# Weighted sums that wait for one bank's division, and an image's first local sum in a buffer of its own

## The chip, the core and the metric

The kernel runs on one core of one Trainium2 chip. Its engines are TensorE (PE in the profile: matmuls, and PEld for the weight loads), VectorE (DVE), ScalarE (ACT), GpSimd (POOL) and SyncE (SP, which here only starts DMAs). TensorE writes its results to PSUM, eight banks of 128 x 512 floats; everything else lies in SBUF. The metric is the device time of one execution in microseconds (us), lower is better.

## The reference

Eight images of 128 channels and 64 x 64 pixels go through two residual blocks. The first one is the long one: a group norm, then two branches that are added. One branch is attention inside windows of 8 x 8 pixels (64 tokens, 16 heads of 8 channels), averaged over rows and columns; the other is a 1x1 convolution followed by three dilated 3x3 convolutions (`local`). The sum goes through an 8x8 depthwise convolution and a 1x1 convolution.

```python
dots = jnp.einsum('whid,whjd->whij', q, k) * d ** (-0.5)
attn = jax.nn.softmax(dots + bias[None], axis=-1)
out = jnp.einsum('whij,whjd->whid', attn, v)          # weighted sums, 64 windows x 16 heads
...
out = ax + ay + local                                  # pooled attention + local branch: "the sums"
out = conv2d(out, w_dw, pad=3, groups=C)               # depthwise 8x8
out = bn(conv2d(out, w_pw), bn_proj)
...
x = x + L0_conv(_gn(x), ...)
x = x + L1_conv(_gn(x), w)                             # second block: 3x3 convolution, int4 weights
```

## The kernel before

The program has three stages. The first (to about 1760 us) computes attention and the local branch for all eight images and stores "the sums" in DRAM; the second does the depthwise convolution for all images, channel by channel; the third does the 1x1 convolution, the second group norm and the 3x3 convolution. The change lies in the first stage.

The first stage goes image by image (`first(b, ...)` on every engine; image 0 and image 7 are written out, images 1 to 6 are a loop). An image has eight **rows** `n` of eight windows, and a row has four **steps** `st`, each of which handles two of the eight units `u` (a unit is two heads for all eight windows of the row). Nothing schedules the work: each engine has its own list, in the order in which the code is written, and the lists meet at semaphores that count up.

What TensorE does in one step, in this order: the bias and products of the next two units for the row maxima; the bias and the products of this step's two units; `subtracted` (takes the maxima off); then `weighted` (probabilities times values) for the two units of the step before, first for `pieces` 0, 1 and 2 of the windows (18 matmuls) and then for piece 3 (6 matmuls); a convolution that makes queries, keys, values or the local branch's input (`pre`, in step 3); and `summed_rows`, that is 36 matmuls of the dilated convolutions and 8 of the pooling, which leave two rows of the sums in PSUM and raise `lc_mm`.

Where the weighted sums lie matters here. Pieces 0 to 2 of units 0 to 3 go to bank 6, those of units 4 to 7 to bank 7; piece 3 of all units goes into a corner of bank 5, the same bank that `summed_rows` writes. VectorE turns them into attention rows by division: `normalise(row, hh)` for pieces 0 to 2 of one half of the units (hh = 0: bank 6, hh = 1: bank 7), and `normalise_fourth(row, hh)` for piece 3, which raises `att_done`. Then `local_sum` adds up the two parts of the sums from bank 5 into one row of the tile `simg` (128 x 128 channels x 36 rows) and raises `lc_ev`. Half 0 of a row is divided in step 2 of the row; half 1 in step 0 of the next.

Three waits are touched by the change. At units 0 and 4 TensorE waits in `weighted` for `att_done`, for all pieces alike, so that the sums of the half before are divided ahead of new ones (L995 is the helper line on which all matmuls are recorded). Ahead of piece 3 it also waits for `lc_ev` of the step before. And VectorE waits for `sum_st` in step 0 of row 2 of each image: the sums of an image are complete at the end of row 1 of the next (`image_end`, L814), SyncE then stores the whole of `simg` with one DMA (`sum_d`, L306), and the next image's first local sum overwrites `simg`, so it may not start until the store is done. There are seven such stores, of images 0 to 6. SyncE starts the load of the next image right behind each.

Of the kernel before, what the change touches and what calls it, by code (L numbers as in the profile page):

```python
# [13 lines left out]
NB, C, H, W = 8, 128, 64, 64  # L14
# [7 lines left out]
HP = NH // 2  # L22
# [64 lines left out]
def build(nc, x, w_pre, w_qkv, w_pw, bn_cols, wl1, wl2, wl3, rpb, w_dw, w1,  # L87
# [5 lines left out]
    with ctx:  # L93
        def sb(name, shape, dt=F32):
            return ctx.enter_context(nc.sbuf_tensor(name, shape, dt))

        def sem(name):
            return ctx.enter_context(nc.semaphore(name))
# [47 lines left out]
        simg = sb("simg", [128, C, RP])  # L146
# [19 lines left out]
                            for k in (2, 3))  # L166
        rden = sb("rden", [128, 4, NH, 1])
        att_f = sb("att_f", [128, 4, NH, D])
        prep = att_f[:, :, :, :].rearrange("p a h d -> p (a h d)")
        ident_s, ident_h, ii_f = prep[:, 0:128], prep[:, 128:192].bitcast(F16), prep[:, 192:192 + TOK]  # L170
        norm_r = shared4[:, 2 * NPB * 256:3 * NPB * 256][:, 0:4 * C].rearrange("p (k c) -> p k c", k=4)
# [37 lines left out]
        S = {n: sem(n) for n in names}  # L209
# [10 lines left out]
        def loc_tile(half, t):  # L220
            return loc[:, half, 0, LOC0 + t * 512:LOC0 + (t + 1) * 512]
# [458 lines left out]
        def _(dve):  # L680
            v = nc.vector
# [65 lines left out]
            def group_var(n, cols):  # L747

                dve.wait_ge(S["gn_ps"], n * 2 + 2)
                v.tensor_copy(gm[:, 1:2], cols[:, 2:3]).then_inc(S["gn_var"], 1)  # L750
# [5 lines left out]
            def low(it, r, k):  # L756

                dve.wait_ge(S["conv_hi"], it * 3 + k + 1)
                if k < 2:
                    lo = (ql[:, r, :, :], kl[:, :, :])[k]  # L760
                    ins = v.tensor_tensor(flat(lo), staging, flat((qh, kh)[k][:, r, :, :]), ALU.subtract)
                else:
                    for par in range(2):
                        for w2 in range(2):
                            dst, src = v_part(v_l, r, w2, par)
                            ins = v.tensor_tensor(dst, src, v_part(v_h, r, w2, par)[0], ALU.subtract)  # L766
                ins.then_inc(S["conv_lo"], 1)
# [7 lines left out]
            def masked_queries(it, r):  # L775
                dve.wait_ge(S["conv_hi"], it * 3 + 1)
                masked(qm, qh[:, r, :, :], r).then_inc(S["q_masked"], 1)

            def row_maxima(it, u):
                dve.wait_ge(S["s_mm"], it * HP + u + 1)  # L780
                v.tensor_reduce(nmx[:, u % NMB, :], ps[:, MAX_BANK + u % 2, :].rearrange("p (w j) -> p w j", w=NWC),  # L781
                                AX.X, ALU.max, negate=True).then_inc(S["m_ready"], 1)
# [11 lines left out]
            def normalise(it, hh):  # L794

                dve.wait_ge(S["pv_mm"], it * HP + (hh + 1) * (HP // 2) + NPB)
                dve.wait_ge(S["attl_done"], it + 1)
                divided(it * 4 + hh * 2 + 1, weighted_sums[hh], 0, 3, slice(hh * HP, (hh + 1) * HP))

            def normalise_fourth(it, hh):  # L800

                divided(it * 4 + hh * 2 + 2, fourth_sums, 3, 4, slice(hh * HP, (hh + 1) * HP)).then_inc(S["att_done"], 1)

            def local_sum(n, m, q):

                rows = simg[:, :, m * 4 + q + 2:m * 4 + q + 3]
                v.tensor_tensor(rows, local_parts[:, 0, :].unsqueeze(2), tl_r[:, :].unsqueeze(2), ALU.add)\  # L807
                    .then_inc(S["lc_own"], 1)
                dve.wait_ge(S["lc_own"], n + 1)
                v.tensor_tensor(rows, local_parts[:, 1, :].unsqueeze(2), rows, ALU.add).then_inc(S["lc_ev"], 1)  # L810
# [6 lines left out]
            def stats(n, t):  # L817
                if t == 0:
                    dve.wait_ge(S["x_ld"], n * 16 + 16)
                return v.bn_stats(stat[:, t, :], x_s[:, t * 512:(t + 1) * 512])  # L820
# [17 lines left out]
            def first(b, start, more):  # L838
                if start:
                    for u in range(2):  # L840
                        row_maxima(0, u)
                for n in range(NWR):
                    row, nr = b * NWR + n, (n + 1) % 2
                    behind, next_row = n or not start, n + 1 < NWR or more
                    for st in range(NST):
                        for u in (2 * st + 2, 2 * st + 3):
                            if u < HP:
                                row_maxima(row, u)
                            elif next_row:
                                row_maxima(row + 1, u - HP)  # L850
                        if behind and st == 0:
                            normalise(row - 1, 1)
                        if st == 2:
                            normalise(row, 0)
                        if next_row and st < 3:
                            low(row + 1, nr, st)
                        if n >= 2 or not start:
                            pair = b * NPAIR + (n - 2) * 4 + st
                            if n == 2 and st == 0:
                                dve.wait_ge(S["sum_st"], b * 16 + 16)  # L860
                            dve.wait_ge(S["lc_mm"], pair + 1)
                        if behind and st == 0:
                            normalise_fourth(row - 1, 1)
                        if st == 2:
                            normalise_fourth(row, 0)
                        if n >= 2 or not start:
                            if more and n == 5 and st == 0:
                                group_spread(b + 1, group_cols)
                            if more and n == 5 and st == 1:
                                group_var(b + 1, group_cols)  # L870
                            local_sum(pair, (n - 2) % NWR, st)
                        if next_row and st == 0:
                            masked_queries(row + 1, nr)
                        if st == 3:
                            dve.wait_ge(S["loc_hd"], row + 1)
                            for tile in range(2):
                                ins = v.scalar_tensor_tensor(out=loc_tile(tile, n)[TOK:128, :],
                                                             in0=staging[tile * TOK:(tile + 1) * TOK, :],
                                                             scalar=t_c[0:TOK, 3 * tile:3 * tile + 1],
                                                             in1=loc_tile(tile, n)[0:TOK, :],  # L880
                                                             op0=ALU.add, op1=ALU.subtract)
                            ins.then_inc(S["loc_ld"], 1)
                        if n == 1 and st == 3 and not start:
                            image_end(b)
                        if more and n in (3, 4):
                            ins = stats(b + 1, (n - 3) * 4 + st)
                            if n == 4 and st == 3:
                                group_stats(b + 1, ins)
                        if more and n == 6 and st == 0:
                            group_ready(b + 1)  # L890
                        if n < 2 and not start:
                            spread_over_row(b, 4 + 2 * n, st)
                        if n >= 6 and more:
                            spread_over_row(b + 1, 2 * (n - 6), st)
# [98 lines left out]
        def _(pe):  # L993
# [101 lines left out]
            def weighted(it, r, u, pieces):  # L1095
                if u == 0:
                    pe.wait_ge(S["conv_lo"], it * 3 + 3)
                if u % (HP // 2) == 0:

                    pe.wait_ge(S["att_done"], it * 2 + 2 + u // (HP // 2))  # L1100
                pe.wait_ge(S["pl_ready"], it * HP + u + 1)
                h0 = 2 * (u % (HP // 2))
                for a in pieces:
                    sums = fourth_sums[:, 0, :, :, :] if a == 3 else weighted_sums[u // (HP // 2)][:, a, :, :, :]
                    ph, pl = (t[:, u % NPB, a * 128:(a + 1) * 128] for t in (probs_h, probs_l))
                    vh, vl = (t[:, r, 2 * a:2 * a + 2, 2 * u:2 * u + 2, :] for t in (v_h, v_l))
                    ins = mm3(sums[:, :, h0:h0 + 2, :], ph, pl, vh, vl)
                if 3 in pieces:
                    ins.then_inc(S["pv_mm"], 1)
# [228 lines left out]
```

## Time and profile before

| | before |
|---|---|
| median of 3 runs | 2352.33 us (2351.31 to 2356.57) |
| the profiled execution's own time | 2347.61 us |
| its span, first to last instruction | 2345.8 us |
| mean granted TensorE clock | 0.980 |
| PE / PEld busy | 91% / 69% |
| DVE / ACT / POOL busy | 67% / 59% / 45% |

The rows of the trace below come from the profiled execution, whose own time is 1.8 us above its span and 4.7 us under the median of the runs. A busy share of PE says that matmuls were in flight, not that they ran at full rate. The bracket at the end of a row of the timeline gives the idle time of the engine ahead of that instruction and the instruction that ended it; a granted clock of 1.00 is 2.4 GHz and 0.50 is 1.2 GHz.

### The profile page before, as it was taken

The page shows a single profiled execution, that of the slowest core. Times are in us where ns is not written, and L with a number is a line of the kernel's source. Part 1 is how long each engine was busy: PE and PEld are TensorE (multiplying, and loading weights), DVE is VectorE, ACT ScalarE, POOL GpSimd, SP SyncE. Part 2 cuts the span into 40 slices and gives each one's busy share as a digit, 9 for nine tenths or more (in the row PEclk, how much of TensorE's full clock was granted, in tenths as well). Part 3 has the DMA queues.
Part 4 walks back from the last instruction along what each step waited for, and adds up shares of the span by engine and source line. Part 5 has one row for each costly group of instructions (what it writes and reads, how often), then busy time and mean ns, then how long its engine had stood idle before and what let it go on. Part 6 is the DMA issues. An engine that isn't in the chain of part 4 may idle for free.

```text
span 2345.8 us, 111743 instructions
## 1 busy us (share of the span) xinstructions
PE 2124.6 (91%) x49547; PEld 1625.0 (69%) x49547; DVE 1578.8 (67%) x3269; ACT 1382.1 (59%) x2305; POOL 1054.3 (45%) x941
## 2 busy tenths in 40 slices
PE   0599989998999999899989989998987999699999
PEld 0377777776777777777777767777777999244444
DVE  5667777776777777777777777776653443566674
ACT  0677777776777777678767777787742343011110
POOL 3255655564555555565556555555552334100000
PEclk9999999999999999999999999999999999799999
DMA  3100020002001000200010020001017999445441
GB/s 111 38 4 4 4 80 4 4 5 79 4 4 54 30 4 5 79 4 4 15 70 4 5 80 4 4 4 44 4 39 184 272 272 298 126 144 170 150 136 63
DMA packets 119592, 152.87 MB, mean 65 GB/s; under 512 B 6586, under 2 KB 106598, under 8 KB 114918
## 3 DMA queue, kind: packets, MB, share of 16 engines
q1 hardware_dynamic: 83424, 126.72, 17.4%
q10 hardware_dynamic: 35718, 19.51, 3.0%
q8 instruction: 361, 5.91, 1.1%
q14 instruction: 89, 0.73, 0.1%
HBM read 92.82 MB, written 50.77 MB: 61 GB/s over the span
## 4 chain that ended last, share of the span: by engine, by line
PE 52%; ACT 20%; DVE 12%; issue 8%; DMA 4%; POOL 1%; ACTq 0%; DVEq 0%; SPq 0%; POOLq 0%
PE ps L995 52%; ACT shared L606 9%; ACT v_h L570 4%; ACT kmh L575 4%; DVE v_l L766 4%; DMA sum_d<-simg 3%; DVE att_f L790 1%; DVE simg L807 1%; DVE simg L810 1%; ACT shared L588 1%; ACT kh L565 1%; DMA shared<-in_x 1%; DVE qm L772 1%; DVE rden L786 1%; DMA out_y<-shared 1%
## 5 line engine op out<-in xcount | busy, mean ns | idle before, releaser
L471 POOL TENSOR_TENSOR shared<-shared 128x512 f16<-128x512 f32 x512 | 593.0, 1160 | 734.9 <-ACT shared L606 734.8
L606 ACT ACTIVATE shared<-ps,shift 128x512 f32<-128x512 f32 (+1 forms) x1024 | 626.4, 687 | 379.8 <-PE ps L995 377.6
L995 PEld LDWEIGHTS ps<-wl,shared 128*128 128x128 f16 x9216 | 407.9, 101 | 55.4 <-issue 9.3
L995 PE MATMUL ps<-wl,shared 128*128 128x86 f16 (+1 forms) x9216 | 422.9, 206 | 9.5 <-DVE simg L810 6.1
L781 DVE TENSOR_REDUCE nmx<-ps 128x8 f16<-128x512 f32 x512 | 328.2, 682 | 24.3 <-PE ps L995 18.9
L995 PE MATMUL ps<-v_h,shared 128*128 128x36 f16 x4096 | 209.3, 179 | 91.2 <-DVE att_f L790 45.7
L484 POOL TENSOR_TENSOR shared<-shared,edge_s 128x512 f16<-128x512 f16 x256 | 267.1, 1065 | 0.0
L995 PE MATMUL ps<-shared,pool_s 128*128 128x256 f16 x2048 | 266.4, 273 | 0.0
L995 PE MATMUL ps<-shared,w1t 128*128 128x512 f16 x1152 | 259.5, 382 | 4.5 <-DVE shared L964 4.5
L995 PEld LDWEIGHTS ps<-qh,kmh 32*128 32x128 f16 x4096 | 179.5, 93 | 109.5 <-issue 109.5
L995 PEld LDWEIGHTS ps<-v_h,shared 128*128 128x128 f16 x4096 | 176.4, 96 | 113.4 <-DVE att_f L790 52.6
L995 PEld LDWEIGHTS ps<-shared,w1t 128*128 128x128 f16 x1152 | 111.1, 98 | 151.1 <-issue 16.9
L995 PE MATMUL ps<-qh,kmh 32*128 32x64 f16 x4096 | 210.2, 190 | 0.0
L766 DVE TENSOR_TENSOR v_l<-ps,v_h 64x256 f16<-64x256 f32 x256 | 113.8, 445 | 142.8 <-ACT v_h L570 140.2
L995 PE MATMUL ps<-ql,kmh 32*128 32x64 f16 x4096 | 207.8, 188 | 0.0
L995 PE MATMUL ps<-qh,kml 32*128 32x64 f16 x4096 | 207.7, 188 | 0.0
L664 ACT ACTIVATE shared<-x_s 128x512 f16<-128x512 f32 x64 | 39.8, 634 | 280.3 <-DVE x_s L959 280.3
L995 PEld LDWEIGHTS ps<-shared,pool_s 128*128 128x128 f16 x2048 | 185.8, 98 | 18.4
L995 PE MATMUL ps<-kh,qm 32*128 32x64 f16 x4096 | 197.1, 197 | 0.0
L807 DVE TENSOR_TENSOR simg<-ps,tl_r 128x128 f32<-128x128 f32 x256 | 99.1, 387 | 143.6 <-PE ps L995 139.9
L995 PE MATMUL ps<-v_l,shared 128*128 128x36 f16 x2048 | 188.5, 178 | 0.0
L995 PEld LDWEIGHTS ps<-ql,kmh 32*128 32x128 f16 x4096 | 183.1, 93 | 0.0
(150 smaller groups left out, 4294.3 us busy)
## 6 DMA issues: line engine op xcount, KB each, us to landing
x_s<-in_x SPq DMA_DIRECT2D x8, 2048.0 KB, 13.3
shared<-in_x SPq DMA_DIRECT2D x32, 512.0 KB, 3.8
out_y<-shared SPq DMA_DIRECT2D x32, 512.0 KB, 2.6
sum_d<-simg SPq DMA_DIRECT2D x7, 2304.0 KB, 8.9
shared<-sum_d SPq DMA_DIRECT2D x24, 504.0 KB, 4.2
dw_d<-v_h ACTq DMA_DIRECT2D x32, 256.0 KB, 7.3
dw_d<-v_l ACTq DMA_DIRECT2D x32, 256.0 KB, 7.1
shared<-dw_d SPq DMA_DIRECT2D x4, 2048.0 KB, 11.5
```

What stands on the lines that cost most here:

```text
L471: g.tensor_tensor(probs_l[:, u % NPB, :], probs[:, u % NPB, :], probs_h[:, u % NPB, :], ALU.subtract)\
L484: return g.tensor_tensor(part[:, 1 + k, :, :], part[:, 0, :, :], edge_s[:, half, k:k + 1, :].to_broadcast([C, WS, W]), ALU.mult)
L565: ins = s.activation(flat((qh, kh)[k][:, r, :, :]), staging, ACT.Copy)
L570: ins = s.activation(dst, src, ACT.Copy)
L575: ins = s.activation(dst[:, :, h, :], src, ACT.Copy, scale=hmask_s[:, h:h + 1])
L588: s.activation(att_h[:, bass.ds(wr + 1, 1), :, :].rearrange("p o a c -> p (o a c)"), att_f[:, :, :, :].rearrange("p a h d -> p (a h d)"), ...
L606: ins = s.activation(t[:, u % NPB, :], ps[:, EXP_BANK + u % 2, :], ACT.Exp, bias=shift[:, 0:1])
L664: s.activation(loc_rows(bor[p][0], t * WS, WS), x_s[:, t * 512:(t + 1) * 512] .rearrange("p (a b) -> p a b", b=W), ACT.Copy).then_inc(S["b ...
L766: ins = v.tensor_tensor(dst, src, v_part(v_h, r, w2, par)[0], ALU.subtract)
L781: v.tensor_reduce(nmx[:, u % NMB, :], ps[:, MAX_BANK + u % 2, :].rearrange("p (w j) -> p w j", w=NWC), AX.X, ALU.max, negate=True).then_in ...
L807: v.tensor_tensor(rows, local_parts[:, 0, :].unsqueeze(2), tl_r[:, :].unsqueeze(2), ALU.add)\
L995: return nc.tensor.matmul(o, l, r, start=start, stop=stop, **kw)
```

## The change

First, `weighted` waits for `att_done` according to the piece. Piece 3 waits for the same count as before. Pieces 0 to 2 wait for one less, that is, for the division before the last: for units 0 to 3 (bank 6) that of half 0 of the row before, for units 4 to 7 (bank 7) that of half 1 of the row before.

Second, the first local sum of an image (row 2, step 0) is written to a new SBUF tile `first_sum`. VectorE's wait for the store moves from step 0 to step 1 of row 2, behind the waits of that step and ahead of its local sum; there VectorE also waits for its own first local sum and copies `first_sum` into its column of `simg`.

```diff
+        first_sum = sb("first_sum", [128, C, 1])
...
             def local_sum(n, m, q):
-                rows = simg[:, :, m * 4 + q + 2:m * 4 + q + 3]
+                rows = first_sum[:, :, :] if m == 0 and q == 0 else simg[:, :, m * 4 + q + 2:m * 4 + q + 3]
...
                             pair = b * NPAIR + (n - 2) * 4 + st
-                            if n == 2 and st == 0:
-                                dve.wait_ge(S["sum_st"], b * 16 + 16)
                             dve.wait_ge(S["lc_mm"], pair + 1)
...
+                            if n == 2 and st == 1:
+                                dve.wait_ge(S["sum_st"], b * 16 + 16)
+                                dve.wait_ge(S["lc_ev"], pair)
+                                v.tensor_copy(simg[:, :, 2:3], first_sum[:, :, :])
                             local_sum(pair, (n - 2) % NWR, st)
...
                 if u % (HP // 2) == 0:
-                    pe.wait_ge(S["att_done"], it * 2 + 2 + u // (HP // 2))
+                    pe.wait_ge(S["att_done"], it * 2 + 1 + u // (HP // 2) + (3 in pieces))
```

VectorE's list at the start of row 2 of the last image, before. `ql` and `kl` are low parts of queries and keys, `rden` and `att_f` belong to `normalise_fourth`, `qm` are the masked queries, `nmx` the row maxima; the names in brackets are the semaphores.

```order
L761 TENSOR_TENSOR ql<-ps,qh 128x512 [waits conv_hi]
L786 RECIPROCAL rden<-ps 128x8 [waits lc_mm,sum_st]
L790 TENSOR_TENSOR att_f<-ps,rden 64x64 [waits row_own]
L790 TENSOR_TENSOR att_f<-ps,rden 64x64
L807 TENSOR_TENSOR simg<-ps,tl_r 128x128
L810 TENSOR_TENSOR simg<-ps,simg 128x128 [waits lc_own]
L772 TENSOR_SCALAR qm<-qh,hmask_s 128x8x64 [waits conv_hi]
L772 TENSOR_SCALAR qm<-qh,hmask_s 128x8x64 x3
L781 TENSOR_REDUCE nmx<-ps 128x8 [waits s_mm] x2
L761 TENSOR_TENSOR kl<-ps,kh 128x512 [waits conv_hi]
L807 TENSOR_TENSOR simg<-ps,tl_r 128x128 [waits lc_mm]
L810 TENSOR_TENSOR simg<-ps,simg 128x128 [waits lc_own]
```

The same place in the changed kernel (its lines are one to three higher):

```order
L762 TENSOR_TENSOR ql<-ps,qh 128x512 [waits conv_hi]
L787 RECIPROCAL rden<-ps 128x8 [waits lc_mm]
L791 TENSOR_TENSOR att_f<-ps,rden 64x64 [waits row_own]
L791 TENSOR_TENSOR att_f<-ps,rden 64x64
L808 TENSOR_TENSOR first_sum<-ps,tl_r 128x128
L811 TENSOR_TENSOR first_sum<-ps,first_sum 128x128 [waits lc_own]
L773 TENSOR_SCALAR qm<-qh,hmask_s 128x8x64 [waits conv_hi]
L773 TENSOR_SCALAR qm<-qh,hmask_s 128x8x64 x3
L782 TENSOR_REDUCE nmx<-ps 128x8 [waits s_mm] x2
L762 TENSOR_TENSOR kl<-ps,kh 128x512 [waits conv_hi]
L873 COPY simg<-first_sum 128x128 [waits lc_ev,sum_st,lc_mm]
L808 TENSOR_TENSOR simg<-ps,tl_r 128x128
```

The wait for the store has moved from the first division of step 0 to the copy, past twelve instructions (the `nmx` row stands for two, the second `qm` row for three); one copy is new, in each of the eight images.

TensorE's list around step 3 of a row, before. `nmx` marks `subtracted`, `v_h` and `v_l` the weighted sums; the first row of sums shown is piece 0 of unit 4, and the row with three waits is piece 3 of the same unit.

```order
L995 MATMUL ps<-ii_h,nmx 64x64 x15
L995 MATMUL ps<-v_h,shared 128x2x18 [waits pl_ready,att_done]
L995 MATMUL ps<-v_l,shared 128x2x18
...
L995 MATMUL ps<-v_h,shared 128x2x18 [waits pl_ready,att_done,lc_ev]
L995 MATMUL ps<-v_l,shared 128x2x18
...
L995 MATMUL ps<-shared,wpre_h 128x512 [waits conv_lo]
```

No matmul of TensorE moves, and each wait stands where it stood; only the count that the first of these two rows waits for is one lower, and the same holds at unit 0.

## Rows read from the trace of the kernel before

**Rows 1.** The page's chain of waits, share of the span by line.

```profile
PE ps L995 52%; ACT shared L606 9%; ACT v_h L570 4%; ACT kmh L575 4%; DVE v_l L766 4%; DMA sum_d<-simg 3%; DVE att_f L790 1%; DVE simg L807 1%; DVE simg L810 1%; ACT shared L588 1%; ACT kh L565 1%; DMA shared<-in_x 1%; DVE qm L772 1%; DVE rden L786 1%; DMA out_y<-shared 1%
```

**Rows 2.** Waits: who waited for whom, us in total, times, longest.

```profile
PE ps L995 <- DVE att_f L790: 45.7, 63, 2.4
DVE rden L786 <- DMA sum_d<-simg: 38.4, 7, 5.8
```

**Rows 3.** The page's DMA issues: count, KB each, median us from issue to landing.

```profile
sum_d<-simg SPq DMA_DIRECT2D x7, 2304.0 KB, 8.9
```

**Rows 4.** Timeline of DVE, image 3, row 1 to row 2: start, us, instruction, [idle before].

```profile
752.02 1.51 DVE L877 SCALAR_TENSOR_TENSOR shared<-ps,t_c,shared 64x512 f16<-64x512 f32 x2
...
756.74 0.69 DVE L761 TENSOR_TENSOR ql<-ps,qh 128x512 f16<-128x512 f32 x1
762.97 0.21 DVE L786 RECIPROCAL rden<-ps 128x8 f32<-128x8 f32 x1 [5.53 <-DMA sum_d<-simg]
```

**Rows 5.** Timeline of PE, image 3, row 2, step 1.

```profile
763.77 0.19 PE L995 MATMUL ps<-v_h,shared 128*128 128x36 f16 x1 [4.36 <-issue]
```

**Rows 6.** Windows: busy of PE, PEld, DVE, ACT, POOL; PEclk, DMA; behind rows 5.

```profile
763.77:770.20 6.43, 6.33 (x72) 4.89 (x72) 6.40 (x9) 4.87 (x8) 4.41 (x4) 0.52 0.37 155
```

**Rows 7.** Timeline of DVE: the last instruction kind of a row (L877), six rows.

```profile
333.26 0.74 DVE L877 SCALAR_TENSOR_TENSOR shared<-ps,t_c,shared 64x512 f16<-64x512 f32 x1
...
365.33 0.74 DVE L877 SCALAR_TENSOR_TENSOR shared<-ps,t_c,shared 64x512 f16<-64x512 f32 x1
...
784.06 0.74 DVE L877 SCALAR_TENSOR_TENSOR shared<-ps,t_c,shared 64x512 f16<-64x512 f32 x1
...
808.89 0.74 DVE L877 SCALAR_TENSOR_TENSOR shared<-ps,t_c,shared 64x512 f16<-64x512 f32 x1
...
1588.61 0.74 DVE L877 SCALAR_TENSOR_TENSOR shared<-ps,t_c,shared 64x512 f16<-64x512 f32 x1
...
1619.74 0.74 DVE L877 SCALAR_TENSOR_TENSOR shared<-ps,t_c,shared 64x512 f16<-64x512 f32 x1
```

**Rows 8.** Timeline of DVE, image 0, row 1's end and row 2, step 1.

```profile
132.15 1.51 DVE L877 SCALAR_TENSOR_TENSOR shared<-ps,t_c,shared 64x512 f16<-64x512 f32 x2 [2.42 <-ACT shared L618]
...
143.31 0.38 DVE L807 TENSOR_TENSOR simg<-ps,tl_r 128x128 f32<-128x128 f32 x1
143.73 0.39 DVE L810 TENSOR_TENSOR simg<-ps,simg 128x128 f32<-128x128 f32 x1
```

**Rows 9.** Timeline of PE, image 0, row 2, step 2: weighted sums begin.

```profile
145.35 0.19 PE L995 MATMUL ps<-v_h,shared 128*128 128x36 f16 x1
```

**Rows 10.** Tile simg: the copy L814, ns min/median/max of eight.

```profile
L814 DVE COPY simg<-simg x8: 276/282/1859, 334.8 to 1771.6; 64x128 f32<-64x128 f32 x8
```

**Rows 11.** Timeline of DVE, image 3, row 6, steps 2 and 3.

```profile
876.90 1.82 DVE L766 TENSOR_TENSOR v_l<-ps,v_h 64x256 f16<-64x256 f32 x4 [2.32 <-ACT v_h L570]
...
878.99 0.46 DVE L790 TENSOR_TENSOR att_f<-ps,rden 64x64 f32<-64x64 f32 x2
...
879.91 0.38 DVE L810 TENSOR_TENSOR simg<-ps,simg 128x128 f32<-128x128 f32 x1
```

**Rows 12.** Timeline of PE, the same place: unit 4's first matmul, piece 3's first.

```profile
879.50 0.19 PE L995 MATMUL ps<-v_h,shared 128*128 128x36 f16 x1 [0.93 <-DVE att_f L790]
...
880.35 0.19 PE L995 MATMUL ps<-v_h,shared 128*128 128x36 f16 x1 [0.23 <-DVE simg L810]
```

**Rows 13.** Timeline of PE, step 3 of image 0's rows 0 and 1.

```profile
103.85 0.21 PE L995 MATMUL ps<-v_h,shared 128*128 128x36 f16 x1 [2.08 <-DVE att_f L790]
...
128.47 0.21 PE L995 MATMUL ps<-v_h,shared 128*128 128x36 f16 x1 [2.39 <-DVE att_f L790]
```

**Rows 14.** Windows: behind step 3's waits in three rows of images 2, 5 and 6.

```profile
538.07:541.60 3.53, 3.53 (x40) 2.76 (x39) 1.39 (x3) 2.98 (x6) 2.31 (x2) 0.56 0.00 0
...
1322.88:1326.40 3.52, 3.52 (x40) 2.84 (x39) 1.42 (x3) 3.00 (x6) 2.31 (x2) 0.52 0.01 2
...
1507.28:1510.80 3.52, 3.52 (x39) 2.76 (x38) 1.42 (x3) 2.99 (x6) 2.31 (x2) 0.53 0.02 5
```

## The prediction

> **What bounds the kernel now.** I read the chain of waits first. More than half of it is TensorE's matmuls, the rest alternates between ScalarE and VectorE steps, and one entry is out of place: 3% is a DMA that stores the sums [rows 1]. In the list of waits I then looked for the two waits that the change touches. TensorE waits 63 times for the divisions (L790), 45.7 us in all, and VectorE waits seven times for the store, 38.4 us in all, at most 5.8 us at a time [rows 2]. The store itself takes 8.9 us from issue to landing [rows 3].
>
> One store in time order: the third one is waited for by VectorE from the end of `ql` at 757.43 to 762.97 [rows 4]. The division that stands behind that wait on VectorE is the one that TensorE's next weighted sums wait for, so TensorE idles 4.36 us until 763.77 [rows 5]. Then it runs 6.43 us at a granted clock of 0.52, that is, almost wholly at the lower level of 1.2 GHz [rows 6], where the same matmuls would have needed about half of that.
>
> What one stall costs is best read from row to row, from the start of one L877 to the next. The third store's row takes 784.06 - 752.02 = 32.04 us; the row behind it, with the same work, takes 808.89 - 784.06 = 24.83 us [rows 4, 7]. The seven rows with a store take 32.07 (the first, 333.26 to 365.33) to 31.13 us (the last, 1588.61 to 1619.74) [rows 7] and sum to 223.26 us. At 24.83 us each they would take 173.81 us. So all that the stores cost is 49.45 us, 7.1 us each: the idle time and some 2.8 us at the lower clock behind it.
>
> **The wait for the store, moved.** Behind it VectorE now gets to the division, the first local sum, four `qm`, two row maxima and `kl` before it needs the store. When does it come to the new wait? Image 0 has a row 2 without a stall: there the local sum of step 1, ahead of which the wait now stands, starts at 143.31, which is 11.16 us behind the L877 at 132.15 [rows 8]. VectorE came away from the third store 762.97 - 752.02 = 10.95 us behind its L877 [rows 4]; the longest wait of the seven is 0.27 us longer than this one's 5.53 [rows 2, 4], so about 11.2 us. The store is over when VectorE arrives, or lacks a few hundredths. If some is left, there is cover: the local sum ends at 143.73 + 0.39 = 144.12 [rows 8], and TensorE needs it only for piece 3 of step 2. The 18 matmuls ahead of piece 3 start at 145.35 [rows 9]; they take 0.62 us, less one matmul's 0.19 in flight, from rows of the same group (880.35 - 0.23 - 879.50) [rows 12], so piece 3 begins at about 145.8. The slack is 1.7 us.
>
> **The copy.** Eight copies of 128 x 128 floats within SBUF, with a strided target. The nearest row is L814, a copy of the same length between columns of `simg` on half as many partitions: 0.28 us as a rule, 1.86 us at the worst [rows 10]. At the lower end it is hidden in the slack; at the upper end 0.16 us stands out in each of eight images, 1.3 us. I take nothing, since seven of L814's eight took 0.28 us or near it. The wait for its own first sum costs nothing, since that sum is several instructions old. Writing the first sum to `first_sum` instead of `simg` replaces one float tile in SBUF by another; I take it at zero, and could be off by 0.1 us either way on a stretch with 1.7 us of slack.
>
> So nearly the whole 49.45 us goes. What is late next in that row is what is late in the row behind it, which is the price I compared with.
>
> **The weighted sums.** This is where the list of waits misleads. In step 3 of a usual row TensorE waits 0.93 us for the division, starts at 879.50, and has done its 18 matmuls at 880.12. Then it waits again, 0.23 us, for a local sum, and starts piece 3 at 880.35 [rows 12]. Both waits end on one string of VectorE instructions: `v_l`, which had itself waited for ScalarE, the division, ending at 879.45, and the local sum, ending at 880.29 [rows 11]. The change lets the 18 matmuls start at 878.57. They do not feed that string. Piece 3 still needs the local sum of 880.29 and still starts at 880.35, and everything that TensorE does behind it is behind it in order. The wait of 0.93 us turns into one of 1.16 us for the local sum. I cost this at nothing in 61 of the 63 places. From the other side, if the waits did go, 45.7 less the two below, 41.2 us, would be gained.
>
> The two others are rows 0 and 1 of image 0, where there is no local sum yet: 2.08 and 2.39 us [rows 13]. There piece 3 waits for the division alone. The 18 matmuls move into the wait and 0.62 us comes off each, 1.2 us; between nothing and 4.5 us (the whole waits), and I take 1.2, as the division itself does not come sooner.
>
> **The sum.** 49.45 + 1.2 = 50.65 us. Against the profiled execution's own 2347.61 us that is 2296.96 us. That execution lies 4.7 us under the median of the runs; from the median, 2352.33, it is **2301.7 us**, which is what I predict, 2.2% less.
>
> **Rivals.** *The clock falls in every row, and the kernel is slower.* In step 3 TensorE's waits were 0.93 and 0.23 us with 18 matmuls between; they become 1.16 us in one piece. One of the rows with the divided wait already lost the clock: 3.53 us at 0.56 behind it [rows 14], which is 3.53 x 0.44 = 1.55 us lost, and two more rows did the same [rows 14]. If the undivided wait does this in all other 58 rows, it costs 90 us, and the time is 2301.7 + 89.9 = 2391.6 us. It decides once 33 more rows lose the clock (50.65 / 1.55). Against it: the stretch from `subtracted` to piece 3 holds the same matmuls and the same idle time as before, in another order. 3%. A lesser form, in only 24 of the 58 rows, those whose wait is near the 0.93 us shown, would take 24 x 1.55 = 37 us of the gain back, 2339 us; 3%.
>
> The Trainium skill (TensorE: Matmul & The Clock Gate, A second HAM failure mode: psum-queue depth-cycling) states that short idle times between groups of matmuls, if they come often enough, make the clock swing between its levels; the three rows agree with that, the other 58 do not, and by that rule this rival would be the likely one.
>
> *The stall comes back one step later.* The store's landing and VectorE's arrival are within 0.3 us of each other in most images. Were the store 1 us later (it shares the DMA engines with the next image's load, as before) and the copy at its 1.86 us, 2.86 - 1.7 = 1.2 us per image would reach TensorE, and up to twice that if the clock falls again: 8 to 17 us, 2310 to 2319 us. 11%.
>
> *The weighted sums' waits do pay.* If piece 3 were not held by the local sum but by TensorE's own pace, 41.2 us more would go: 2260 us. Only the 0.23 us would have to be something else than it is named. 3%.
>
> *The stall is not the store's.* If something else than this wait held TensorE in those rows, say ScalarE, which waits for the same division, the time would stay at about 2351 us. VectorE's seven waits are all named by the DMA and end on its landing; 2%.
>
> **How the numbers follow.** 78% for the forecast, whose own range is 2294 (4.5 us instead of 1.2 in image 0, and three clock falls of 1.55 us that need not come again) to 2309 (the copies at their worst, some falls more, and the spread of the runs). To leave out no more than two in ten I reach into the second rival: **2294 to 2317 us**. A measurement of this kernel can't tell under 0.2% (4.7 us) from no change. Faster by more than that: the forecast, the lesser clock rival, the returned stall and the paying waits, 95%; within 0.2%: 2%; slower: 3%.
>
> **What would show it.** In the profile after, VectorE's wait for the store is gone from the list of waits, or is below 0.1 us at L873; the seven rows with a store take 24.7 to 25.3 us; TensorE's idle time of over 4 us and the half clock behind it are gone. TensorE's wait for L790 is gone in step 3 and the one for L810 has grown by the same 41 us, with rows as long as before, 24.83 us behind row 2. The copy takes 0.3 us, now and then over 1. I am wrong if rows without a store change by more than 0.1 us, if L873 waits for the store for more than 1.7 us, or if more than ten rows show a granted clock near 0.5 behind step 3.

## The result, and the profile after

The changed kernel takes 2318.11 us (median of 4 runs, 2314.76 to 2330.1), against 2354.45 (4 runs, 2351.31 to 2358.79) of the kernel before beside it: ratio 0.9854, 95% interval 0.9814 to 0.9894. It is faster, by 36 us where 50.65 were forecast, and 1.1 us above the range. Profiled execution against profiled execution it is 2314.76 against 2347.61 us, 32.85 us less, where the prediction had 50.65 less.

The list of waits of the changed kernel, for the two waits that the change touches (us in total, times, longest):

```profile
PE ps L998 <- DVE simg L811: 64.2, 67, 1.6
...
DVE simg L873 <- PE ps L998: 5.0, 3, 2.7
```

VectorE's wait for the store [rows 2] is gone from the list, and the copy L873 waits for TensorE alone. TensorE's wait for the division, 45.7 us before [rows 2], is gone too except in image 0, and the one for the local sum has grown from 20.8 to 64.2 us. The store is the same [rows 3], from the page's DMA issues:

```profile
sum_d<-simg SPq DMA_DIRECT2D x7, 2304.0 KB, 9.0
```

VectorE's timeline in image 3, from the end of row 1 to the end of row 3, which answers to [rows 4, 7]:

```profile
746.28 1.51 DVE L880 SCALAR_TENSOR_TENSOR shared<-ps,t_c,shared 64x512 f16<-64x512 f32 x2
...
751.61 0.20 DVE L787 RECIPROCAL rden<-ps 128x8 f32<-128x8 f32 x1
...
756.92 0.69 DVE L762 TENSOR_TENSOR kl<-ps,kh 128x512 f16<-128x512 f32 x1 [1.65 <-ACT kh L566]
757.97 0.37 DVE L873 COPY simg<-first_sum 128x128 f32<-128x128 f32 x1 [0.36 <-PE ps L998]
758.20 0.38 DVE L808 TENSOR_TENSOR simg<-ps,tl_r 128x128 f32<-128x128 f32 x1
...
773.02 1.51 DVE L880 SCALAR_TENSOR_TENSOR shared<-ps,t_c,shared 64x512 f16<-64x512 f32 x2
...
797.85 1.51 DVE L880 SCALAR_TENSOR_TENSOR shared<-ps,t_c,shared 64x512 f16<-64x512 f32 x2
```

The division starts 5.33 us behind L880 instead of 10.95. VectorE comes to the copy at 11.69 us, after the store has landed (10.84 us). Still the row takes 773.02 - 746.28 = 26.74 us, and the one behind it 24.83. The seven rows with a store now take 29.56, 29.48, 26.74, 26.21, 27.00, 26.34 and 24.83 us, 190.16 in all against 223.26: 33.10 us of the 49.45 are gone, and 16.35 are left.

What is left is a new stop of TensorE. Its timeline in row 2 of image 1 and of image 3:

```profile
343.88 0.43 PE L998 MATMUL ps<-v_h,shared 128*128 128x36 f16 x2 [2.88 <-issue]
...
760.67 0.18 PE L998 MATMUL ps<-qh,kmh 32*128 32x64 f16 x1 [1.32 <-issue]
```

Both times TensorE stands inside a group of matmuls whose operands and semaphores were there; the first comes after 17 of 18 weighted sums of a group. "issue" means that the profile knows of nothing it waited for. Six of the seven rows have such a stop, 2.88, 2.89, 1.32, 1.19, 1.52 and 1.32 us long; image 7, whose store has no load behind it, has none and takes 24.83. Behind image 1's stop there is a stretch at the lower clock, as the window shows (busy of PE, PEld, DVE, ACT, POOL, then PEclk, DMA share, GB/s):

```profile
343.88:350.30 6.42, 6.37 (x118) 4.71 (x120) 1.60 (x4) 3.15 (x5) 3.09 (x3) 0.73 0.50 212
```

The other differences are small. Image 0's row 2 ends 1.65 us earlier, most of which turns out below to be the spread between executions. Rows that lose the clock once (26.85 instead of 25.3 us) are four against three, 1.55 us more. -33.10 - 1.65 + 1.55 = -33.2, against -32.8 between the spans.

### The profile page after: what moved, and what is told of

Its sections match the earlier page's. It is cut to its first block, busy times and chain, and to the rows that moved or that the text cites. A ratio compares the mean times of both kernels' runs of the same rounds, so it can differ in the third digit from the quotient of the medians.

```text
span 2313.0 us, 111757 instructions
## 1 busy us (share of the span) xinstructions
PE 2109.1 (91%) x49547; PEld 1621.6 (70%) x49547; DVE 1560.7 (67%) x3277; ACT 1380.1 (60%) x2305; POOL 1060.3 (46%) x941
## 3 DMA queue, kind: packets, MB, share of 16 engines
q1 hardware_dynamic: 83424, 126.72, 17.8%
q8 instruction: 361, 5.91, 1.1%
## 4 chain that ended last, share of the span: by engine, by line
PE 54%; ACT 21%; DVE 11%; issue 8%; DMA 2%; POOL 1%; ACTq 0%; DVEq 0%; SPq 0%; POOLq 0%
PE ps L998 54%; ACT shared L607 9%; ACT v_h L571 4%; ACT kmh L576 4%; DVE v_l L767 4%; DVE att_f L791 1%; DVE simg L808 1%; ACT shared L589 1%; DMA shared<-in_x 1%; DVE simg L811 1%; ACT kh L566 1%; DMA out_y<-shared 1%; DVE rden L787 1%; DVE shared L967 1%; DVE x_s L962 1%
## 6 DMA issues: line engine op xcount, KB each, us to landing
x_s<-in_x SPq DMA_DIRECT2D x8, 2048.0 KB, 13.6
```

## What TensorE waits for in the new stop

Each execution moves 361 packets over a queue of its own, which the page lists with the DMA queues (packets, MB, share of 16 engines):

```profile
q8 instruction: 361, 5.91, 1.1%
```

These are 16 KB pages of instructions, in the middle of the first stage one every 4.6 us. That they are TensorE's follows from the counts: a row has about 1400 instructions of TensorE, under 80 of any other engine, and 5 or 6 pages. The DMA view of the changed kernel from 333 to 345 us, which is the store of image 1 and the beginning of the load behind it (the first two lines are 40 slices of 0.3 us, busy share in tenths and GB/s):

```profile
DMA  0001001008909091790909299198409999597939
GB/s 0 0 0 55 0 0 27 0 0 369 614 0 983 0 922 61 307 676 0 983 0 922 61 553 369 61 676 184 116 0 437 444 382 437 218 601 273 601 164 710
...
q1 hardware_dynamic: 221, 3.62, 77.9%
q8 instruction: 2, 0.03, 1.0%
```

Two pages came in 12 us, where the pace asks for nearly three. I took the start of each page's packet, and the start of the first and of the last packet of the two transfers, from the trace, in us behind L880 of row 1 (L877 in the kernel before):

```
                                      pages                       store, load
changed, image 1                      0.90   8.44  14.35  18.60   2.9 to 14.7
changed, image 3                     -0.15   5.63  12.15  16.30   2.9 to 15.2
changed, image 4                     -0.77   3.16  11.53  15.18   2.9 to 15.5
before, image 1                       1.04   8.49  14.18  21.13   2.9 to 14.8
a row without transfer (from 437.75)  1.04   4.90   8.75  13.49   none
```

A page that falls due while the store or the load fills the DMA engines comes late; in image 1 it starts at 8.44 instead of about 4.9. TensorE's stop in image 1 lies from 7.9 to 10.8 us behind L880 and ends 1.4 us after that page has landed. The kernel before shows the same late page. There TensorE stood still from 7.4 to 11.9 us for the division anyway.

The Trainium skill (Runtime: NRT & Kernel Launch, Instruction fetch mechanics) states that each engine's instruction memory is refilled in 16 KiB blocks over a DMA queue that its sequencer drives, and that crossing into a new block is mostly hidden. The trace agrees on the block (5.91 MB over 361 packets, 16.4 KB each) and, in the rows without a transfer, on the hiding; beside the store it is not hidden.

## The experiments

My theory was that the buffer gives the whole gain, the weighted sums' waits give nothing, and what stays in six rows is TensorE's instructions, held up behind the transfers. The rivals: that the earlier weighted sums do the harm (the clock, or the order of the work); that the stop belongs to the place in the program; and that the bytes beside TensorE's work count, at whatever pace they come.

**The wait for one bank alone.** The kernel before with one line changed:

```diff
-                    pe.wait_ge(S["att_done"], it * 2 + 2 + u // (HP // 2))
+                    pe.wait_ge(S["att_done"], it * 2 + 1 + u // (HP // 2) + (3 in pieces))
```

> The kernel before with the weighted sums' wait changed, and nothing else. Theory (the moved waits are worth nothing where a local sum ends next): only rows 0 and 1 of image 0 get shorter, by 0.6 to 0.9 us each, all others stay at 24.83 to 25.30 us, the seven rows with a store at 31 to 32 us; the time is 1 to 3 us under the kernel before, which is within the noise. Rival 1 (the undivided wait of about 1.2 us makes the clock fall): more rows of 26.8 us than the three of before, and the time is 5 to 15 us above the kernel before; this would be what is missing from the forecast. Rival 2 (the waits pay): 20 to 40 us under it.

2347.97 us (median of 10 runs), ratio 0.9997, 0.9983 to 1.0012. Its waits:

```profile
PE ps L995 <- DVE simg L810: 89.8, 75, 5.0
DVE rden L786 <- DMA sum_d<-simg: 39.7, 7, 5.9
```

The 45.7 us for the division [rows 2] are gone from the list, and the wait for the local sum is now the long one, the stalls on the store among it. The time can't be told from that of the kernel before. In the list of before it read:

```profile
PE ps L995 <- DVE simg L810: 20.8, 69, 1.6
```

Two rows lose the clock, so there is no harm either. The run shows something else besides. With the weighted sums free of the division, TensorE's timeline in the first store row reads:

```profile
344.16 0.19 PE L995 MATMUL ps<-v_h,shared 128*128 128x36 f16 x1 [2.90 <-issue]
345.97 0.21 PE L995 MATMUL ps<-v_h,shared 128*128 128x36 f16 x1 [1.62 <-DVE simg L810]
```

TensorE starts again at 344.16, and VectorE waits for the store until 344.38. The stop of 2.90 us is thus there in the kernel before as well, under the stall on the store, and can be seen as soon as TensorE does not stand there for another reason.

**The buffer alone.** The changed kernel with the old wait:

```diff
-                    pe.wait_ge(S["att_done"], it * 2 + 1 + u // (HP // 2) + (3 in pieces))
+                    pe.wait_ge(S["att_done"], it * 2 + 2 + u // (HP // 2))
```

> The changed kernel with the old wait of the weighted sums: only the small buffer and the moved wait for the store. Theory: it holds nearly the whole gain, 1 to 3 us above the changed kernel, about 2320 us; six of the seven rows with a store take 26 to 30 us, with a stop of TensorE that no semaphore explains. Rival 1 (the moved waits of the weighted sums cost the missing 15 us through the clock): about 2302 us, and the rows with a store near 24.83 us.

2320.02 us (4 runs), ratio 0.988, 0.9863 to 0.9898, which can't be told from the changed kernel's. The store rows take 30.43, 29.36, 27.11, 27.48, 26.47, 26.58 and 24.84 us: the gain and the rest are both the buffer's.

**Load behind the store.** In the changed kernel SyncE starts the next image's load only when the store is done:

```diff
                     sp.wait_ge(S["xl_done"], b * 8 + 8)
+                    if not start:
+                        sp.wait_ge(S["sum_st"], b * 16 + 16)
                     sp.dma_start(x_s[:, :], image(x, b + 1)).then_inc(S["x_ld"], 16)
```

> The changed kernel, but SyncE starts the next image's load only when the store has landed, in images 1 to 6. Theory A (TensorE's instructions come late while the store and the load together are on the DMA engines): the stops of 1.2 to 2.9 us shrink or go, the six rows take 24.8 to 26 us, 8 to 16 us under the changed kernel. Theory B (either transfer alone makes the instructions late): the stops stay, perhaps at another place, within 4 us of the changed kernel. Rival (the stop belongs to the place in the program, the loop's first rows, and not to the transfers): unchanged within 3 us, the stops at the same instructions as in the changed kernel.

2315.98 us (4 runs), ratio 0.9864, 0.9844 to 0.9884, which can't be told from the changed kernel's. The load's packets move from 8.9 to 15.4 us behind L880 to 11.9 to 18.6, and image 3's stop comes at another matmul:

```profile
757.78 0.22 PE L1000 MATMUL ps<-v_h,shared 128*128 128x36 f16 x2 [2.25 <-issue]
```

Six stops again, of 1.32 to 2.89 us, none in image 7. Image 3's stop ends 9.86 us behind L880, beside the store alone. It is not the two transfers' overlap that does it, and the stop is not bound to one matmul.

**No load.** Images 1 to 7 load 64 of their 4096 columns, so that the rest of the tile keeps old data:

```diff
-                    sp.dma_start(x_s[:, :], image(x, b + 1)).then_inc(S["x_ld"], 16)
+                    sp.dma_start(x_s[:, 0:64], image(x, b + 1)[:, 0:64]).then_inc(S["x_ld"], 16)
```

> The changed kernel, but of the images 1 to 7 only the first 64 of 4096 columns are loaded, so the later images are not the reference's; the work on them is the same. Theory A (store and load together): rows with a store at 24.8 us like the last image's, which has no load behind its store; 14 to 18 us under the changed kernel. Theory B (either alone): the stops during the store stay (2.9 us in images 1 and 2), those 13 to 14 us behind the row's start go, 5 to 10 us under. Rival (place in the program): unchanged within 3 us.

2310.62 us (4 runs), ratio 0.9836, 0.9816 to 0.9856. The interval overlaps the changed kernel's; the rows tell more. Those with a store take 29.55, 29.47 and then five times 24.82 to 24.84 us. The stop of images 1 and 2 stays:

```profile
344.84 0.19 PE L998 MATMUL ps<-v_h,shared 128*128 128x36 f16 x1 [2.77 <-issue]
```

So the stops of images 3 to 6 are the load's and those of images 1 and 2 the store's. The pages tell why the images differ. Without the load they start at 0.85 and 8.44 us in image 1, but at -0.34, 3.12 and 8.89 in image 3. In image 1 a page is fetched before the store's first packet at 2.9, and the next falls due in the middle of it. In image 3 one gets through as the store begins and the next is wanted about when it ends; that one is late only if the load is queued there. Image 3 can go either way: with the load behind the store, its page got through only at 7.63 us, and its stop was the store's.

**Traffic in a row without a transfer.** The changed kernel, in which SyncE also copies 2 MB from DRAM to DRAM in each image, behind row 5:

```diff
+                sp.wait_ge(S["attl_done"], b * NWR + 6)
+                sp.dma_start(copy_d[:, :], image(x, b)).then_inc(S["copied"], 16)
...
```

> The changed kernel, and in row 5 of each of the eight images SyncE copies 2 MB from DRAM to a DRAM buffer that nothing reads; no engine but SyncE waits for it. Theory (a large transfer holds back the next 16 KB page of TensorE's instructions until its packets are through, and TensorE stops without a semaphore when it has used up what it had): rows 5 or 6 of most images get a stop of 1 to 3 us and grow from 25.47 and 25.30 us by 1 to 5 us, the time is 8 to 30 us above the changed kernel. Rival (the stops belong to the place in the program, the first rows of the loop): rows 5 and 6 stay as they are but for single rows of 26.85 us, within 4 us of the changed kernel.

2333.26 us (3 runs), ratio 0.9917, 0.9886 to 0.9947, which is 15 us above the changed kernel by the medians and 9 by the profiled executions; the intervals just touch, so the size is uncertain. The rows show it: all eight images now have a stop of 1.19 to 1.75 us in this row, image 0, which has no store, and image 7 among them. Images 1 and 7:

```profile
434.16 0.31 PE L1002 MATMUL ps<-ii_h,nmx 64*64 64x64 f16 x9 [1.38 <-issue]
...
1663.78 0.20 PE L1002 MATMUL ps<-qh,kmh 32*128 32x64 f16 x1 [1.69 <-issue]
```

These matmuls have nothing to do with the store, the local sums or the load. The place in the program is ruled out: traffic makes the stop. So is a contest for SBUF, as this copy reads and writes DRAM alone.

**The load in quarters.** The changed kernel with the load in four DMAs of 512 KB, held back until `lc_mm` of steps 0, 1, 2 and 2 of row 2:

```diff
...
-                    sp.dma_start(x_s[:, :], image(x, b + 1)).then_inc(S["x_ld"], 16)
+                    for k in range(4):
+                        if not start:
+                            sp.wait_ge(S["lc_mm"], b * NPAIR + 1 + min(k, 2))
+                        load_quarter(b + 1, k)
...
```

> The changed kernel, but the next image's load is cut into four quarters of 512 KB, started behind steps 0, 1, 2 and 2 of row 2 (images 1 to 6); the store stays whole. Theory (a page waits only for what is queued at once): images 1 and 2 keep their stop of 2.9 us, which is the store's, and rows of 29.5 us; images 3 to 6, whose stop of 1.2 to 1.5 us is the load's, come to 24.8 to 25.3 us; 5 to 8 us under the changed kernel, near the one with next to no load. Rival (it is the amount moved in the row that counts, not how it is cut): stops of the same sum, within 3 us of the changed kernel.

2313.52 us (4 runs), ratio 0.9847, 0.9825 to 0.9869, which can't be told from the changed kernel's. The stops of images 3 to 6 shrink to 0.34 to 0.49 us (rows of 25.35 to 25.51), those of the store stay. Image 1's row grows from 29.56 to 31.41 us; a second stop, of 0.83 us, stands at its end, behind the last two quarters, which are queued together. In images 3 and 1:

```profile
759.43 0.18 PE L1007 MATMUL ps<-qh,kmh 32*128 32x64 f16 x1 [0.34 <-issue]
...
342.20 0.21 PE L1007 MATMUL ps<-v_h,shared 128*128 128x36 f16 x1 [2.88 <-issue]
```

**Both in parts, in the same row.** Three first local sums are buffered, the store goes in three parts in steps 0 to 2 of row 2, and the load's quarters right behind them:

```diff
...
+                    if k and not start:
+                        sp.wait_ge(S["lc_mm"], b * NPAIR + k)
+                    if k < 3 and not start:
+                        store_part(b, k)
+                    if more:
+                        for c in ((), (0,), (1,), (2, 3))[k]:
+                            load_quarter(b + 1, c)
...
```

> The changed kernel with three first sums in small buffers, so that the store has until step 3 of row 2, and both transfers cut: the store in three parts of up to 864 KB (at once, behind step 0, behind step 1), the load in quarters (behind step 0, behind step 1, two behind step 2). Theory: no page waits long enough, all seven rows take 24.8 to 25.5 us, 14 to 18 us under the changed kernel, about 2302 us. Rival (the amount counts): the six rows keep 26 to 29.5 us, within 4 us of the changed kernel. A third way: VectorE's two copies of 256 and 128 columns or the later store make a new wait in step 3, and the rows take 26 to 27 us.

2315.79 us (2302.62 to 2321.67, 4 runs), ratio 0.9842, 0.9799 to 0.9884: not to be told from the changed kernel. The expected 24.8 us is missed; the store rows take 27.13, 28.52, 29.14, 26.37, 25.87, 25.66 and 24.64. The stop at 7.9 us is gone, but others stand later in row 2: in images 1 to 3 they end at 24 to 25 us, behind the two quarters that are queued together there, in images 4 to 6 at about 18 us, behind a part of the store and a quarter, and some later. In image 3:

```profile
766.18 0.28 PE L1018 MATMUL ps<-wl,shared 128*128 128x86 f16 x3 [2.79 <-issue]
```

This left open whether the sum of the bytes counts or how much is queued at once.

**Both in parts, spaced.** The same parts, each issued when the one before is done or nearly so: the store's in steps 0, 1 and 2 of row 2, the quarters in step 3 of row 2, steps 0 and 2 of row 3 and step 0 of row 4. Each quarter has a semaphore of its own and VectorE waits for it where it first reads it.

```diff
...
+                for k in range(7):
...
+                    if k and not start and (more or k < 3):
+                        sp.wait_ge(S["lc_mm"], b * NPAIR + (0, 1, 2, 3, 4, 6, 8)[k])
+                    if k < 3 and not start:
+                        store_part(b, k)
+                    if more and k >= 3:
+                        load_quarter(b + 1, k - 3)
...
```

> The changed kernel with the two transfers cut and spread: the first three local sums of an image go to buffers, the store goes in three parts (steps 0, 1 and 2 of row 2, 768 or 576 KB each), the next image's load in four quarters of 512 KB (step 3 of row 2, steps 0 and 2 of row 3, step 0 of row 4), so that never more than one part is queued, and VectorE waits for each quarter only where it reads it. Theory A (TensorE stops because its instruction pages stand behind whatever is queued on the DMA engines): no page can be later than one part needs, about 3 us of the 8.9 us that the whole store takes, so no stop of over 1 us is left in rows 2; the seven store rows take 24.8 to 25.4 us, rows 3 and 4 gain at most 0.3 us each, and the time is 2314.8 - 16.35 + 4 = 2302 to 2308 us, under the changed kernel's. Theory B (what counts is the sum of bytes moved beside TensorE's work, at whatever pace): the lateness is only moved, rows 2 to 4 together cost what row 2 did, and the time stays at 2313 to 2318 us.

2298.66 us (2294.61 to 2301.27, 4 runs), ratio 0.9772, 0.9756 to 0.9788, clear of the intervals of the changed kernel and of the parts without spacing. Its page of DMA issues, and VectorE's timeline over image 1's rows 2 and 3 (the larger store parts are 864 KB, not the 768 of the expectation):

```profile
x_s<-in_x SPq DMA_DIRECT2D x32, 512.0 KB, 3.7
...
sum_d<-simg SPq DMA_DIRECT2D x14, 864.0 KB, 4.5
```

```profile
334.32 0.74 DVE L899 SCALAR_TENSOR_TENSOR shared<-ps,t_c,shared 64x512 f16<-64x512 f32 x1
...
358.97 0.74 DVE L899 SCALAR_TENSOR_TENSOR shared<-ps,t_c,shared 64x512 f16<-64x512 f32 x1
...
383.79 0.74 DVE L899 SCALAR_TENSOR_TENSOR shared<-ps,t_c,shared 64x512 f16<-64x512 f32 x1
```

Six of the store rows take 24.65 us and one 24.78: 172.68 in all; the 16.35 us are gone, and another 1.1. In image 1 the pages start at 0.86, 5.18, 8.84 and 13.80 us, with parts of the transfers from 2.9 to 4.9, 6.1 to 8.8 and 12.1 to 13.6. The same bytes move beside TensorE's work, so it is not their sum that counts. That what is queued at once counts is read from the pages' times; as the load now reaches into row 4, the run does not part this from the lower rate in row 2. Some of the lateness has moved: row 4 takes 26.22 us in image 1 and 25.30 in image 2, where 24.83 us is usual. One stop of over 0.6 us is left in the first stage, in row 4 behind the last quarter of image 1:

```profile
388.97 0.24 PE L1017 MATMUL ps<-wl,shared 128*128 128x84 f16 x2 [1.03 <-issue]
```

**All stops together.** The changed kernel and the seven kernels made from it have 46 stops of TensorE of 0.6 us or more that no semaphore ends, in the first stage's rows. Every one of them ends 1.2 to 1.6 us after a page has landed, and in 44 of the 46 neither the matmul behind the stop nor its weight load waits for any semaphore. (The matmul of [rows 5], also marked "issue", does: it starts 0.1 us after VectorE's division has ended at 763.66.) With one page every 4.6 us, a moment chosen at random would fall into that stretch about once in ten times. The profile itself does not name missing instructions; they are read from this agreement, and from the transfers that make, move and remove the stops.

## Why the prediction missed

The step that failed is the last of the part on the store: "So nearly the whole 49.45 us goes. What is late next in that row is what is late in the row behind it, which is the price I compared with." The row behind has the same matmuls, but no transfer beside it, and I took it as the price of a row with a store. The 4.36 us stall [rows 5] covered the pages that come late behind the store and the load. Without it 16.35 us of the 49.45 stay: 9.38 in images 1 and 2, whose page falls due in the store, and 6.97 in images 3 to 6, whose page falls due in the load. The spaced parts give all of it back: the 49.45 us were the transfers' price, but only 33.1 of them were paid at VectorE's wait.

In terms of the profiled executions 17.8 us are missing, 50.65 - 32.85: 16.35 for the pages, 1.55 for one more row that loses the clock, less 0.45 that image 0 gave beyond the 1.2, and 0.35 that other rows and the later stages leave. The last three are no more than executions differ by.

The trace of before held a sign of it: the instructions' queue stands on its page, and its packets come as late as in the changed kernel (the table above). I asked what else VectorE or ScalarE would wait for, but not what TensorE itself needs from the DMA engines.

The other steps, in their order:

- The store and VectorE meet at about 11 us, as forecast, and it did not decide: in images 4 to 7 the copy starts at 11.26 to 11.40 us, 0.02 to 0.48 us after the store has landed and with at most 0.07 us idle ahead of it; in images 1 to 3 VectorE comes later.
- The copy takes 0.28 to 0.37 us in images 1 to 3 and 0.65 to 0.81 us in the other five, more than the 0.3 us forecast as a rule. It is hidden even so: image 7's row takes 24.83 us with a copy of 0.71. The first sums take 0.29 us into the buffer where they took 0.39.
- The weighted sums' waits are worth nothing where a local sum is near. In row 6 of image 4 the wait is in one piece, for the local sum, 1.22 us where 1.16 were argued from [rows 11, 12], and the row takes 25.30 us:

```profile
1073.33 0.19 PE L998 MATMUL ps<-v_h,shared 128*128 128x36 f16 x1 [1.22 <-DVE simg L811]
```

- In image 0 the two waits stay, shorter, and ahead of piece 3 alone (2.08 and 2.39 us before, [rows 13]). What that gains is not shown: image 0's row 2 ends 1.65 us earlier than before, but 1.20 earlier in the run with the old waits too (155.70 us against 156.90), and between 154.91 and 156.88 in the eight profiles with the new ones. The 1.2 that were taken are within this spread.

```profile
103.15 0.19 PE L998 MATMUL ps<-v_h,shared 128*128 128x36 f16 x1 [1.85 <-DVE att_f L791]
...
127.10 0.19 PE L998 MATMUL ps<-v_h,shared 128*128 128x36 f16 x1 [1.65 <-DVE att_f L791]
```

- The clock does not fall in every row: four rows do against three, and two with the one-bank wait alone.
- The rival of the stall that comes back one step later had the right time, 2310 to 2319 us, by luck, as the mechanism is another. It is not the store's landing that holds VectorE, but the store's and the load's bytes that hold TensorE.

## What to carry to other kernels

A stall can hide a second lateness that shares its cause. Before its whole price is counted as the gain, ask what else the same transfer delays, the instruction stream included; a neighbouring row is a fair price only if the same transfers run beside it. Where a large DMA must run beside an engine that is short of nothing else, cut it and space the parts, so that little is queued at any time; here, cutting both without spacing moved the stops and showed no gain.

## What the runs showed of the hardware

- TensorE stops for want of instructions while the DMA engines are full: up to 3.3 us at a time (beside image 2's store, in the run with the added traffic), in 46 of 46 cases until 1.2 to 1.6 us after a 16 KB page has landed, with nothing named by the profile but "issue".
- In image 1 a page that was due at about 4.9 us starts at 8.44, and one of the store's 128 records starts only as that page ends (9.36 and 9.38 us), the other 127 by 8.38. So the page waited behind most of the store, though not behind all of it. Behind a first part of 864 KB it starts at 5.18 us, with the part's last packet. In image 3, however, one started at 5.63, in the middle of the store. The Trainium skill (DMA: Bandwidth & Descriptors, Queues, rings and completion order) states that each DMA engine goes round its queues packet by packet, and that a packet of several descriptors is finished first. If an engine's whole share of the store, 8 of its 128 records, were one packet, image 3's page would not agree, nor would image 1's if it went over the engine whose record starts as it ends. Which engine carries a page, and when it is asked for, is not in the trace, so this stays open.
- After image 1's stop of 2.88 us the granted clock is 0.73 as a mean from 343.88 to 350.30: it is at 1.2 GHz for about half of that. 6.42 x 0.27 = 1.7 us are lost there, so that stop and clock together explain 4.6 of the 4.7 us by which the row is too long.
